# An audio tower on one core: layer norms centred by a product on TensorE, squared and copied by ScalarE, with the front's second half on bank y and a third buffer of products

## Chip, cores, metric

One core of a Trainium2 chip. The metric is the device time of one execution in microseconds, lower is better. The kernel before takes 776.43 us, the median of three executions (772.51 to 777.83).

## What is computed

Eight batches of 371 tokens with 128 channels run through a token layer and two layers of mixer and feed-forward. Every array stands transposed: channels on the 128 partitions, the tokens of a batch along the free dimension. Cut to what matters (all fp32):

```python
h = tok(x)                                   # 5-tap linear, relu, batch norm
h = h + ssm(layernorm(h))                    # the "front" and the "scan"
h = h + moe0(layernorm(h))                   # "experts": 2 of 8 per batch, gelu
h = h + attn(layernorm(h))                   # "attention"
h = h + moe1(layernorm(h))                   # "last layer": all 8, gated by top-k over tokens

def layernorm(x): return (x - x.mean(-1)) / sqrt(x.var(-1) + 1e-5)

def ssm(x):                                  # a second norm with gain and bias, then
    xn = (x - mu) * rsqrt(var + 1e-5) * ln_g + ln_b
    xi, z = split(xn @ W_in.T)
    xc = silu(conv4(xi) + conv_b)            # 256 channels: two halves
    dt, Bm, Cm = split(xc @ W_x.T); dt = softplus(dt @ W_dt.T + b_dt)
    for t: s = exp(dt[t] * A) * s + dt[t] * Bm[t] * xc[t]; y[t] = (s * Cm[t]).sum(states)   # 16 states
    return ((y + xc * D) * silu(z)) @ W_out.T
```

There are four norms a batch: that of the front (the norm of a norm, done as one), that of the experts, and two in the attention part (before the attention, called 3, and before the last layer, called 4). A norm runs along channels, that is along partitions, so its mean is a product on TensorE with a matrix of 1/128.

## The kernel before

The program is written engine by engine, with semaphores between them. A batch's scan has 16 units of two states each: for each unit ScalarE writes two decays exp(dt*A) into a ring of two PSUM areas (`decay_unit`, L838), VectorE scans them in place (`scan_unit`, L1082, two instructions) and multiplies the states by the rows of C into a buffer of products `read` (`times_c`, L1064). GpSimd computes the drive of each group of two units (L699) and adds a group's four products in two steps (L708, L710); TensorE sums the eight groups, four for each half of the channels, into bank y by a product with the identity (`add_group`, L1389 and L1391), and VectorE gates each half with silu(z) (`gate`, L1070). There are two buffers of products, so `times_c` of a group waits (`read_summed`) until the group two before it has been summed on y.

Around the scan the other work is woven. Turn n has 32 slots (two a unit) and holds the scan of batch n, the experts of n-1, the attention of n-2 and the front of n+1. The tables `FRONT_AT`, `EXPERTS_AT`, `ATTENTION_AT` (`_END_AT` and `_LAST_AT` for the last batches), `PAIRS_AT`, `SUM_AT`, `DRIVE_AT` and `GATED_AT` say after which slot each step is issued; they set nothing but the order on each engine, which runs its list strictly in that order. On ScalarE the decay of unit u+1 stands at slot 2u, and whatever is placed between two even slots stands between two decays; the ring lets ScalarE be only one unit ahead. Turns 2 to 6 have all four parts. Turn 7 has no front, and the first round of the top-k (`choice`) on VectorE. Turns 8 and 9 have no scan: they finish experts and attention, with parts of the last layer at `PARTS8_AT` and `PARTS9_AT`; the other parts of the last layer (64 in all) follow.

A norm before: TensorE forms the mean in PSUM (L1342, L1422, L1466, L1514), VectorE subtracts it (L1045, L1102, L1147, L1194), ScalarE squares the difference (L780, L853, L888), TensorE forms the variance (L1346, L1426, L1470, L1518), ScalarE takes Ln and Exp in place, VectorE multiplies (L1052, L1105, L1150, L1199). Each result of TensorE lies in a bank shared by its part: f for the front, a for the experts (with some tiles on f), p for the attention, y for the scan's sums. The second half of the front (conv L1365, gate product L1371, the activations L796 and L801) uses bank a, so the experts' first product (`A_OUT`, L1417) waits for the front's last read of it (L1414), and the front's for the experts of the batch before (L1364).

Of the kernel before, what the change touches and what calls it, by code (L numbers as in the profile page):

```python
# [34 lines left out]
def audio_tower(nc, x_t, tok_w, vec_in, conv_w, w_in, w_x, w_dt, w_out, gate_w, gate_b, moe0, qkv_w,  # L35
# [24 lines left out]
    with ExitStack() as ctx:  # L60
# [18 lines left out]
        mean_mat = sb("mean_mat", [P, P])  # L79
        ident = sb("ident", [P, P])  # L80
# [83 lines left out]
        hid1_low_own = [sb(f"hid1_low_own{k}", [P, 2 * TE]) for k in range(2)]  # L164
# [6 lines left out]

        first_phase = ExitStack()
# [17 lines left out]
        scan_area = first_sb("scan_area", [P, 4, GROUP * T])  # L190
        drive = [by_state(scan_area[:, i, :]) for i in range(2)]
        read = [by_state(scan_area[:, 2 + i, :]) for i in range(2)]
# [29 lines left out]
        sb("to_scan_area", [P, 728])  # L222
        low_areas = [a[:, :] for a in (hid1_low_front, hid1_low_b, *hid1_low_own)]
        hid1_low_wide = by_f(low_areas)
        hid1_low = [a[:, :, 0:T] for a in hid1_low_wide]

        weights_hi = sb("weights_hi", [P, 2 * E * 256])
        hi_areas = [sb(f"hid1_hi{k}", [P, 2 * TE])[:, :] for k in range(2)]
        sb("to_c_area", [P, 352])
# [54 lines left out]
        read_summed = signal("read_summed", NG, head=2)  # L284
# [59 lines left out]
        def grant(eng, s):  # L344
# [8 lines left out]
        PAIRS_END_AT = (7, 7, 8, 12, 13, 16, 25, 42)  # L353
        SUM_END_AT = (11, 14, 21, 26, 27, 29, 31, 35)
        GATED_END_AT = (20, 35)
# [5 lines left out]
        ATTENTION_AT = dict(mean3=0, center3=0, square3=0, var3=4, rs3=1, norm3=2, q=7, q_copy=2, k=4, k_copy=4, v=8,  # L361
                            v_copy=8, low=8, lowest=8, score=(12, 16, 20), top=(10, 12, 14), exp=(9, 13, 15),
                            scale=15, diag=15, turn=(21, 21, 21), turned=(15, 17, 14), attn=23, add=20, mean4=23,
                            center4=21, square4=23, var4=27, rs4=29, norm4=29, router=30, top4=30, exp4=28, prob4=30,
                            gates=30, gates_copy=30)
        EXPERTS_END_AT = dict(out=3, h1=5, mean=8, center=6, square=8, var=12, rs=13, norm=10, gate=16, top=14,
                              exp=16, pair=17, wcol=16, weigh=17, mix=18, up0=(18, 19, 20, 21),
                              gelu0=(16, 19, 19, 22), down0=26, add0=26, up1=(22, 22, 25, 25), gelu1=(17, 22, 23, 25),
                              down1=30, add1=30)
        ATTENTION_END_AT = dict(mean3=2, center3=0, square3=6, var3=3, rs3=8, norm3=3, q=6, q_copy=8, k=12, k_copy=8,  # L370
                                v=12, v_copy=8, low=25, lowest=13, score=(13, 16, 15), top=(3, 13, 12),
                                exp=(16, 16, 16), scale=17, diag=17, turn=(17, 18, 19), turned=(18, 18, 19), attn=20,
                                add=19, mean4=22, center4=24, square4=24, var4=26, rs4=26, norm4=25, router=30,
                                top4=27, exp4=27, prob4=27, gates=31, gates_copy=26)
        ATTENTION_LAST_AT = dict(mean3=0, center3=0, square3=0, var3=3, rs3=2, norm3=3, q=6, q_copy=5, k=7, k_copy=5,
                                 v=7, v_copy=8, low=34, lowest=5, score=(9, 12, 15), top=(8, 11, 12),
                                 exp=(10, 14, 14), scale=12, diag=15, turn=(16, 18, 19), turned=(16, 18, 19), attn=18,
                                 add=19, mean4=21, center4=22, square4=23, var4=24, rs4=24, norm4=25, router=28,
                                 top4=25, exp4=27, prob4=29, gates=30, gates_copy=30)
        CHOICE_AT = (10, 20, 20, 20, 24, 25, 25, 25, 26, 27, 31, 29, 29)  # L380
        PARTS8_AT = (10, 17, 17, 17, 17, 18, 18, 20, 22, 26, 26, 25, 31, 31)
        PARTS9_AT = (0, 0, 4, 6, 8, 9, 10, 12, 15, 16, 16, 16, 16, 18, 20, 22, 23, 25, 25, 29)
        SECOND_CHOICE_AT = (2, 2, 3, 5, 5, 5, 11, 13, 11, 13, 17, 22, 23)
        EARLY_RESULTS = 1
        CHOOSE_FROM = 34
        LONE_GATES = 20
        LAG = 3
# [598 lines left out]
        def _(dve):  # L986
# [53 lines left out]
            def front(b, i):  # L1040
                yield FRONT_AT["center"]
                if b < 2:
                    dve.wait_ge(tok_normed, B if b else 1)
# [622 lines left out]
```

## Time and profile before

| | before |
|---|---|
| median of three executions | 776.43 us |
| the profiled execution | 773.43 us |
| its span, first to last instruction | 771.6 us |
| busy: TensorE, VectorE, ScalarE, GpSimd | 595.0, 579.9, 505.0, 477.5 us |
| granted clock of TensorE, mean | 0.885 of full speed |

The profile is of one execution. Its page gives busy times, the chain that ended last, and groups of instructions by source line with what ended the idle time before them. Its views list single instructions in order of time (start, length, and in brackets the idle time of that engine before the instruction and who ended it), waits by line, and busy times by stretch. PE is TensorE, DVE VectorE, ACT ScalarE, POOL GpSimd. The first 52 us are the token layer and the front of batch 0; the turns 0 to 7 follow, of some 61 us from the second on; the last scan ends at 535 us, and the last layer, begun at 560 us, runs to the end.

### The profile page before, as it was taken

The numbers are of one execution on the slowest core, as the hardware profiler recorded it, in microseconds if no ns is written. First come the engines' busy times: TensorE is split into PE (matmuls) and PEld (weight loads), VectorE is DVE, ScalarE is ACT, GpSimd is POOL, SyncE is SP. The second block draws the span as 40 slices with busy tenths as digits, with TensorE's granted clock in tenths as the row PEclk, the third lists the DMA queues.
The fourth block names the chain that finished last, engine by engine and source line by source line (L and its number), as shares of the span: only waits on it lengthen the run. The fifth ranks groups of instructions, "written<-read, shape, count | busy, mean of one in ns | idle before, by whom it ended". The sixth has DMA issues, their size and how long they took to land. (4 is left out here: it accounts for less than half of the span.)

```text
span 771.6 us, 7592 instructions
## 1 busy us (share of the span) xinstructions
PE 595.0 (77%) x2128; PEld 379.0 (49%) x2128; DVE 579.9 (75%) x990; ACT 505.0 (65%) x937; POOL 477.5 (62%) x338
## 2 busy tenths in 40 slices
PE   6657456787778688768778776678699988969998
PEld 3323122344444344434344443334286868869897
DVE  2328988699879969978978979989453466558986
ACT  2266546757767857876776784444466788687675
POOL 0048997877768886886786796853443544543343
PEclk9777558799989989998998997767889998999999
DMA  6052521710730640441361171003010000010000
GB/s 152 0 206 116 211 105 48 286 40 3 265 117 3 210 172 1 174 170 40 105 238 41 56 277 54 29 27 120 10 56 11 12 2 1 0 42 9 11 12 21
DMA packets 17607, 66.57 MB, mean 86 GB/s; under 512 B 2822, under 2 KB 6430, under 8 KB 17502
## 3 DMA queue, kind: packets, MB, share of 16 engines
q1 hardware_dynamic: 17278, 65.87, 24.8%
q8 instruction: 17, 0.28, 0.1%
q10 hardware_dynamic: 288, 0.23, 0.1%
q14 instruction: 24, 0.20, 0.1%
HBM read 62.38 MB, written 2.18 MB: 84 GB/s over the span
## 5 line engine op out<-in xcount | busy, mean ns | idle before, releaser
L1082 DVE TENSOR_TENSOR_SCAN psum<-psum,scan_area 128x371 f32<-128x371 f32 x256 | 223.8, 919 | 54.5 <-ACT psum L838 33.7
L699 POOL TENSOR_TENSOR scan_area<-carried,b_area 128x1484 f32<-128x1484 f32 x63 | 193.2, 3072 | 22.0 <-DVE psum L1082 21.3
L838 ACT ACTIVATE psum<-carried,neg_a 128x371 f32<-128x371 f32 x256 | 134.6, 562 | 53.5 <-DVE scan_area L1064 53.4
L708 POOL TENSOR_TENSOR scan_area<-scan_area 128x742 f32<-128x742 f32 x64 | 96.0, 1501 | 85.6 <-DVE scan_area L1064 85.4
L1064 DVE TENSOR_TENSOR scan_area<-psum,c_area 128x742 f32<-128x742 f32 x128 | 118.4, 925 | 13.4 <-PE psum L1391 10.9
L1256 DVE TENSOR_TENSOR hid_g<-hid,psum 128x742 f32<-128x742 f32 x64 | 59.2, 926 | 52.7 <-ACT hid L950 25.2
L1535 PE MATMUL psum<-x_parts,weights_hi 128*128 128x372 f32 x256 | 84.9, 367 | 6.6 <-ACT gates_hl L938 4.3
L950 ACT ACTIVATE hid<-psum,vecs 128x371 f32<-128x371 f32 x128 | 66.1, 569 | 29.6 <-PE psum L1535 29.2
L1391 PE MATMUL psum<-scan_area,ident 128*128 128x371 f32 x128 | 64.3, 590 | 22.7 <-POOL scan_area L710 22.6
L1443 PE MATMUL psum<-xn,expert 128*128 128x371 f32 x128 | 53.6, 544 | 16.3 <-ACT hid L879 15.2
L710 POOL TENSOR_TENSOR scan_area<-scan_area 128x371 f32<-128x371 f32 x64 | 62.3, 973 | 5.0
L955 ACT ACTIVATE hid_hi<-hid_g 128x742 fp32r<-128x742 f32 x64 | 52.7, 824 | 8.2 <-DVE hid_g L1256 8.2
L1535 PEld LDWEIGHTS psum<-x_parts,weights_hi 128*128 128x128 f32 x256 | 49.9, 199 | 11.6 <-DVE hid_g L1256 4.4
L753 POOL TENSOR_TENSOR hid_low_own<-hid_g,hid_hi 128x371 fp32r<-128x371 f32 x32 | 29.4, 942 | 38.2 <-ACT hid_hi L955 38.2
L1391 PEld LDWEIGHTS psum<-scan_area,ident 128*128 128x128 f32 x128 | 28.0, 231 | 45.8 <-POOL scan_area L710 30.3
L1350 PE MATMUL psum<-front_area,w_conv 128*128 128x371 f32 x128 | 46.6, 521 | 5.0 <-ACT front_area L789 5.0
L879 ACT ACTIVATE hid<-psum,expert 128x371 f32<-128x371 f32 x64 | 35.8, 570 | 18.4 <-PE psum L1443 17.2
L1443 PEld LDWEIGHTS psum<-xn,expert 128*128 128x128 f32 x128 | 24.5, 210 | 43.2 <-ACT hid L879 31.6
L1535 PE MATMUL psum<-hid_hi,weights_hi 128*128 128x372 f32 x128 | 44.1, 344 | 0.8 <-DVE hid_low_own L1269 0.8
L1535 PE MATMUL psum<-x_parts,weights_low 128*128 128x372 f32 x128 | 44.3, 346 | 0.0
L1452 PE MATMUL psum<-hid,expert 128*128 128x371 f32 x128 | 43.3, 480 | 0.6
L1535 PE MATMUL psum<-hid_hi,weights_low 128*128 128x372 f32 x128 | 43.0, 336 | 0.0
(222 smaller groups left out, 1183.8 us busy)
## 6 DMA issues: line engine op xcount, KB each, us to landing
b_area<-b_dram SPq DMA_DIRECT2D x32, 742.0 KB, 6.3
c_area<-c_dram SPq DMA_DIRECT2D x32, 742.0 KB, 4.3
expert<-moe SPq DMA_DIRECT2D x16, 514.5 KB, 3.7
weights_raw<-moe_w SPq DMA_DIRECT2D x4, 512.0 KB, 5.5
x_area<-xn SPq DMA_DIRECT2D x8, 185.5 KB, 2.1
out<-out_sb SPq DMA_DIRECT2D x8, 185.5 KB, 1.9
x_area<-x_t SPq DMA_DIRECT2D x1, 562.5 KB, 7.1
x_area<-x_t SPq DMA_DIRECT2D x1, 561.0 KB, 9.3
```

Of the source, the lines that this page charges most:

```text
L699: pool.tensor_tensor(drive[g % 2], dtu[i][:, half:half + 1, :].to_broadcast([P, GROUP, T]), b_rows[:, GROUP * states:GROUP * (states + 1), ...
L708: pool.tensor_tensor(r[:, 0:2, :], r[:, 0:2, :], r[:, 2:4, :], ALU.add).then_inc(pairs_added.sem, 1)
L710: pool.tensor_tensor(r[:, 0, :], r[:, 0, :], r[:, 1, :], ALU.add).then_inc(pairs_added.sem, 1)
L838: act.activation(ring[u % 2][:, k, 0:T], dt[i][:, half, :], ACT.Exp, scale=neg_a[:, at:at + 1])\
L950: ins = act.activation(hid1[e % 2][:, f, :], banks[:, f, 0:T], ACT.Gelu, bias=vec(k))
L955: act.activation(hid1_hi[e % HID].bitcast(F32R), hid1_g[e % 2], ACT.Copy)\
L1064: dve.tensor_tensor(read[u // 2 % 2][:, UNIT * (u % 2):UNIT * (u % 2 + 1), :], ring[u % 2][:, :, 0:T], c_rows[:, UNIT * states:UNIT * (sta ...
L1082: ins = dve.tensor_tensor_scan(h, h, drive[u // 2 % 2][:, UNIT * (u % 2) + k, :], 0.0, ALU.mult, ALU.add)
L1256: dve.tensor_tensor(hid1_g[e % 2], hid1[e % 2], gate_rows[:, 0:T].unsqueeze(1).to_broadcast([P, 2, T]), ALU.mult)\
L1391: mm(y_bank[:, 0:T], ident[:, :], read[g % 2][:, 0, :], start=False, stop=last)\
L1443: mm(place[:, 0:T], w[:, W1_AT + P * m:W1_AT + P * (m + 1)], xn2[:, :], start=True, stop=True).then_inc(a_mm.sem, 1)
L1535: ins = mm(out, w.bitcast(F32R), x.bitcast(F32R), start=(start and k == 0), stop=(stop and k == 2))
```

## The change

A matrix `center_mat`, the identity less 1/128, is made by one more GpSimd instruction at the start. The first product of every norm takes it in place of the matrix of 1/128, so that PSUM holds the centred values. VectorE's subtraction is gone. ScalarE squares from PSUM, and copies the centred values from PSUM to SBUF behind it. (At batch 0 VectorE's normalisation of the other batches moves up, as it no longer stands behind a wait.)

The front's second half uses bank y instead of a. So its conv waits until the batch before the scanned one is gated (`y_gated_ready`), the first sum of each batch on y waits for the front's last read (`f_read`, F_Z + 2), and the experts' first product no longer waits for the front.

There are three buffers of products: `times_c` waits for the group three before it. The SBUF for it comes from moving two areas of the last layer. All tables of places are new.

```diff
+        center_mat = sb("center_mat", [P, P])
+        READS = 3
-        read_summed = signal("read_summed", NG, head=2)
+        read_summed = signal("read_summed", NG, head=READS)
-        DRIVE_AT = (27, 0, 5, 7, 8, 8, 14, 14)
-        PAIRS_AT = (4, 7, 8, 9, 13, 19, 32, 36)
-        SUM_AT = (9, 17, 21, 23, 26, 29, 36, 39)
-        GATED_AT = (20, 38)
+        DRIVE_AT = (18, 1, 2, 6, 7, 9, 16, 17)
+        PAIRS_AT = (4, 5, 7, 11, 16, 26, 30, 34)
+        SUM_AT = (13, 18, 18, 26, 28, 32, 36, 40)
+        GATED_AT = (23, 36)
-        FRONT_AT = dict(mean=0, center=0, square=0, var=5, rs=1, norm=2, xi0=7, xi1=7, silu=8, z0=11, z1=11, silu1=8,
-                        silu_z=8, bc=15, bc_copy=12, dt0=19, abs0=14, dt1=20, abs1=19, soft=19, dtu=20)
+        FRONT_AT = dict(mean=3, center=3, square=0, var=5, rs=1, norm=3, xi0=8, xi1=8, silu=8, z0=11, z1=11, silu1=8,
+                        silu_z=7, bc=12, bc_copy=10, dt0=14, abs0=14, dt1=22, abs1=19, soft=19, dtu=16)
-        EXPERTS_AT = dict(out=12, h1=10, mean=14, center=11, square=11, var=18, rs=13, norm=14, gate=20, top=15,
-                          exp=16, pair=18, wcol=25, weigh=21, mix=23, up0=(27, 27, 28, 28), gelu0=(24, 25, 23, 23),
-                          down0=25, add0=28, up1=(25, 28, 28, 28), gelu1=(25, 25, 24, 25), down1=29, add1=30)
+        EXPERTS_AT = dict(out=11, h1=10, mean=13, square=11, var=15, rs=12, norm=14, gate=21, top=15, exp=16, pair=18,
+                          wcol=23, weigh=21, mix=23, up0=(24, 24, 28, 29), gelu0=(24, 24, 24, 24), down0=27, add0=28,
+                          up1=(26, 30, 28, 30), gelu1=(24, 24, 22, 25), down1=30, add1=31)
...
-                                center4=24, square4=24, var4=26, rs4=26, norm4=25, router=30,
-                                top4=27, exp4=27, prob4=27, gates=31, gates_copy=26)
+                                square4=23, var4=25, rs4=30, norm4=24, router=28, top4=26, exp4=11, prob4=26,
+                                gates=31, gates_copy=30)
...
-        PARTS8_AT = (10, 17, 17, 17, 17, 18, 18, 20, 22, 26, 26, 25, 31, 31)
+        PARTS8_AT = (11, 16, 16, 16, 17, 18, 20, 20, 31, 31, 31, 30, 30, 30)
...
+            pool.wait_ge(ident_step, 3)
+            pool.tensor_scalar(center_mat[:, :], ident[:, :], 1.0 / P, None, ALU.subtract).then_inc(ident_step, 1)
...
-                wait(act, f_read, b, F_MEAN + 1)
-                act.activation(f_square, f_centered, ACT.Square).then_inc(f_squared.sem, 1)
+                wait(act, f_mm, b, F_MEAN + 1)
+                act.activation(f_square, f_bank[:, 0:T], ACT.Square).then_inc(f_squared.sem, 1)
+                act.activation(f_centered, f_bank[:, 0:T], ACT.Copy).then_inc(f_read.sem, 1)
...
-                wait(dve, f_mm, b, F_MEAN + 1)
-                dve.tensor_tensor(f_centered, cols(tok_y, b), f_bank[:, 0:T], ALU.subtract)\
-                   .then_inc(f_read.sem, 1)
...
-                    wait(dve, read_summed, b, u // 2 - 1)
+                    wait(dve, read_summed, b, u // 2 + 1 - READS)
...
-                mm(f, mean_mat[:, :], cols(tok_y, b), start=True, stop=True).then_inc(f_mm.sem, 1)
+                mm(f, center_mat[:, :], cols(tok_y, b), start=True, stop=True).then_inc(f_mm.sem, 1)
...
-                if b >= 3:
-                    wait(pe, a_read[0], b - 2, 0)
-                conv(1, a_bank[:, 0:T])
+                if b >= 2:
+                    wait(pe, y_gated_ready, b - 2, 2)
+                conv(1, y_bank[:, 0:T])
...
                     wait(pe, y_gated_ready, b, half)
+                    if half == 0 and b + 1 < B:
+                        wait(pe, f_read, b + 1, F_Z + 2)
                     mm(y_bank[:, 0:T], diag_d[:, half, :], xc[i][:, half, :], start=True, stop=False)
...
                 wait(pe, y_gated_ready, b, 2)
-                if b + 2 < B:
-                    wait(pe, f_read, b + 2, F_Z + 2)
                 place = tile(A_OUT)
```

The norms of the experts and of the attention are edited as the front's is. In the tables that the diff leaves out, the same keys go (the centres) and the other places move by a few slots.

## Rows read from the trace of the kernel before

**Rows 1.** Page, part 1: busy time, share, instructions of each engine.

```profile
PE 595.0 (77%) x2128; PEld 379.0 (49%) x2128; DVE 579.9 (75%) x990; ACT 505.0 (65%) x937; POOL 477.5 (62%) x338
```

**Rows 2.** Stretches: length, then busy PE, PEld, DVE, ACT, POOL, clock, DMA.

```profile
51.90:113.25 61.35, 32.37 (x61) 15.49 (x62) 53.46 (x65) 32.50 (x59) 57.26 (x33) 0.59 0.47 173
...
297.69:359.31 61.62, 47.89 (x154) 25.81 (x153) 52.37 (x89) 44.71 (x88) 46.97 (x27) 0.94 0.34 120
...
480.34:541.66 61.32, 44.35 (x109) 22.87 (x109) 56.26 (x115) 27.22 (x56) 32.49 (x20) 0.75 0.16 55
541.66:602.81 61.15, 51.43 (x212) 38.10 (x212) 26.34 (x51) 38.98 (x73) 26.02 (x37) 0.89 0.08 24
```

**Rows 3.** Groups by line: count, busy us, mean ns, idle before and releaser.

```profile
L1102 DVE TENSOR_TENSOR e_centered<-h,psum 128x371 f32<-128x371 f32 x8 | 4.3, 541 | 2.3 <-PE psum L1422 2.3
...
L1194 DVE TENSOR_TENSOR a_centered<-tok_y,psum 128x371 f32<-128x371 f32 x8 | 4.2, 527 | 0.9 <-PE psum L1514 0.9
...
L806 ACT ACTIVATE front_area<-psum 128x371 f32<-128x371 f32 x8 | 3.7, 460 | 0.0
```

**Rows 4.** Waits of DVE from 236.26 to 420.65 us: total, times, longest.

```profile
DVE psum L1082 <- ACT psum L838: 15.2, 3, 5.1
DVE scan_area L1064 <- PE psum L1391: 2.6, 4, 0.8
DVE h L1098 <- PE psum L1417: 2.2, 3, 0.8
DVE front_area L1045 <- PE psum L1342: 1.9, 3, 0.6
```

**Rows 5.** Timeline of a steady turn, around the experts' gelus: start, length.

```profile
325.96 0.50 ACT L888 ACTIVATE a_square<-a_centered 128x371 f32<-128x371 f32 x1
...
328.01 1.06 ACT L838 ACTIVATE psum<-carried,neg_a 128x371 f32<-128x371 f32 x2 [0.30 <-DVE scan_area L1064]
...
329.09 1.28 ACT L879 ACT_TABLE_LOAD   x1
...
337.62 2.06 ACT L838 ACTIVATE psum<-carried,neg_a 128x371 f32<-128x371 f32 x4
...
338.29 1.76 DVE L1082 TENSOR_TENSOR_SCAN psum<-psum,scan_area 128x371 f32<-128x371 f32 x2 [5.05 <-ACT psum L838]
```

**Rows 6.** The same turn's seam: norm 3 and the front's norm.

```profile
346.49 1.57 PE L1466 MATMUL psum<-h,mean_mat 128*128 128x371 f32 x2 [0.99 <-ACT gates_t L927]
...
348.75 0.51 ACT L888 ACTIVATE a_square<-a_centered 128x371 f32<-128x371 f32 x1 [1.45 <-DVE a_centered L1147]
...
350.33 1.18 PE L1470 MATMUL psum<-a_square,mean_mat 128*128 128x371 f32 x2
...
353.45 1.06 ACT L838 ACTIVATE psum<-carried,neg_a 128x371 f32<-128x371 f32 x2
```

**Rows 7.** Timeline of DVE in the prologue and in turn 1.

```profile
28.91 0.54 DVE L1045 TENSOR_TENSOR front_area<-tok_y,psum 128x371 f32<-128x371 f32 x1 [1.93 <-PE psum L1342]
...
105.07 0.93 DVE L1064 TENSOR_TENSOR scan_area<-psum,c_area 128x742 f32<-128x742 f32 x1 [2.08 <-PE psum L1391]
...
117.77 0.93 DVE L1064 TENSOR_TENSOR scan_area<-psum,c_area 128x742 f32<-128x742 f32 x1 [1.32 <-PE psum L1391]
...
121.30 0.54 DVE L1098 TENSOR_TENSOR h<-tok_y,psum 128x371 f32<-128x371 f32 x1 [0.93 <-PE psum L1417]
```

**Rows 8.** Timeline: first sum on y, front's last read, product before group 3.

```profile
362.26 0.79 PE L1391 MATMUL psum<-scan_area,ident 128*128 128x371 f32 x2
...
364.63 1.10 ACT L801 ACTIVATE carried<-psum 128x371 f32<-128x371 f32 x2 [0.52 <-PE psum L1355]
...
367.82 0.92 DVE L1064 TENSOR_TENSOR scan_area<-psum,c_area 128x742 f32<-128x742 f32 x1
```

**Rows 9.** Timeline of ACT in turn 8: table loads around the last router.

```profile
603.42 1.28 ACT L923 ACT_TABLE_LOAD   x1
...
606.89 1.28 ACT L950 ACT_TABLE_LOAD   x1
```

More of the change, by code:

```diff
@@ L189, in audio_tower @@
         tok_w_sb = b_area[:, 0:3 * P].rearrange("p (k o) -> p k o", k=3)
-        scan_area = first_sb("scan_area", [P, 4, GROUP * T])
+        scan_area = first_sb("scan_area", [P, 2 + READS, GROUP * T])
         drive = [by_state(scan_area[:, i, :]) for i in range(2)]
-        read = [by_state(scan_area[:, 2 + i, :]) for i in range(2)]
+        read = [by_state(scan_area[:, 2 + i, :]) for i in range(READS)]
         c_area = first_sb("c_area", [P, STATES * T])
@@ L366, in audio_tower @@
[L366 to L373, printed above, removed]
-                                top4=27, exp4=27, prob4=27, gates=31, gates_copy=26)
@@ L375, in audio_tower @@
[L375 to L379, printed above, removed]
@@ new lines, in audio_tower @@
+        ATTENTION_AT = dict(mean3=3, square3=0, var3=5, rs3=1, norm3=2, q=7, q_copy=3, k=8, k_copy=4, v=11, v_copy=8,
+                            low=11, lowest=9, score=(12, 14, 17), top=(10, 12, 14), exp=(9, 12, 15), scale=15,
+                            diag=15, turn=(23, 23, 23), turned=(15, 17, 18), attn=24, add=20, mean4=24, square4=22,
+                            var4=27, rs4=28, norm4=29, router=31, top4=30, exp4=29, prob4=30, gates=31, gates_copy=30)
+        EXPERTS_END_AT = dict(out=5, h1=6, mean=8, square=9, var=12, rs=12, norm=7, gate=14, top=15, exp=16, pair=16,
+                              wcol=16, weigh=17, mix=18, up0=(18, 19, 20, 23), gelu0=(18, 20, 20, 21), down0=27,
+                              add0=25, up1=(23, 23, 24, 25), gelu1=(21, 21, 25, 23), down1=29, add1=26)
@@ new lines, in audio_tower @@
+        ATTENTION_END_AT = dict(mean3=0, square3=8, var3=2, rs3=9, norm3=2, q=8, q_copy=9, k=11, k_copy=10, v=11,
+                                v_copy=7, low=10, lowest=16, score=(13, 14, 11), top=(4, 9, 11), exp=(13, 13, 14),
+                                scale=13, diag=15, turn=(15, 18, 19), turned=(17, 18, 20), attn=20, add=25, mean4=24,
+                                square4=23, var4=25, rs4=30, norm4=24, router=28, top4=26, exp4=11, prob4=26,
+                                gates=31, gates_copy=30)
@@ new lines, in audio_tower @@
+        ATTENTION_LAST_AT = dict(mean3=0, square3=0, var3=3, rs3=3, norm3=3, q=6, q_copy=6, k=8, k_copy=6, v=8,
+                                 v_copy=6, low=16, lowest=18, score=(9, 11, 13), top=(8, 11, 14), exp=(10, 14, 3),
+                                 scale=11, diag=14, turn=(16, 17, 18), turned=(15, 17, 18), attn=20, add=20, mean4=21,
+                                 square4=23, var4=25, rs4=24, norm4=24, router=28, top4=25, exp4=28, prob4=29,
+                                 gates=31, gates_copy=31)
@@ L486, in audio_tower, with read_of @@
         router_exp = p_bank[:, 3 * E:6 * E].rearrange("p (s e) -> p s e", s=3)
+        def read_of(b, g):
+            return read[(NG * b + g) % READS]
         def a_done(eng, b, n):
@@ L1370, in front @@
                 wait(pe, f_read, b, F_XI + 2)
-                gates(1, a_bank[:, 0:T])
+                gates(1, y_bank[:, 0:T])
                 yield FRONT_AT["bc"]
```

70 lines of the change are left out of this document (27 added, 43 removed).

## The prediction

> **What bounds the kernel now.** Read the page's busy times first [rows 1]. TensorE and VectorE are busy for three quarters of the span, ScalarE and GpSimd for some 65%: no engine is full over the whole, so the stretches have to be read one by one. I cut the span at VectorE's gates of a batch's second half, one cut a turn [rows 2]. In turns 0 and 1 GpSimd is busy for 57.26 of 61.35 us: drives and pair sums set the pace, and VectorE follows. In a steady turn VectorE is busy for 52.37 of 61.62 us, ScalarE for 44.71, TensorE for 47.89. Turn 7 is VectorE's (56.26 of 61.32, with the top-k). In turn 8 TensorE is the busiest (51.43 of 61.15).
>
> Next, VectorE's waits in three steady turns [rows 4]. The longest is the same in each turn: 15.2 us in three waits, 5.05 us each, for a decay from ScalarE. The others are small: 2.6 us for a buffer of products, 2.2 for the experts' first product, 1.9 for the front's mean, all in three turns.
>
> Then the timeline around that long wait [rows 5]. ScalarE writes one pair of decays at 328.01, loads the gelu table at 329.09, runs eight gelus and a second load, and writes the next decays at 337.62. The ring holds two units, so VectorE runs dry and scans again at 338.29. Between the squaring at 325.96 and those decays ScalarE is idle only for the 0.30 us and short waits for TensorE between gelus. So the steady turn closes through ScalarE: whatever VectorE saves ahead of 328.01 buys only what ScalarE can follow.
>
> Last, the seam of the turn [rows 6]. Norm 3's mean starts on TensorE at 346.49; the square is done at 349.26 (348.75 + 0.51), but its variance starts at 350.33, because TensorE's list holds the front's mean and a sum in front of it. Ln and Exp of both norms follow, and the decay behind them starts at 353.45. The seam is TensorE's chain at 1.18 to 1.57 us a product; the subtraction is a side branch of it.
>
> **The change, part by part.** *Removed from VectorE:* 32 subtractions, in four groups of eight of 527 to 541 ns [rows 3]: 32 x 0.534 = 17.1 us, 2.1 us a turn. *Added to ScalarE:* 32 copies from PSUM. The row of the same form is the front's copy at 460 ns [rows 3]: 14.7 us, 1.8 us a turn. The square changes its source from SBUF to PSUM; the trace has none from PSUM, and the bounds are 460 ns (that copy) and the 0.50 us of the square now [rows 5]: I take no change. The mean's product keeps its size, so TensorE gains nothing and loses nothing. GpSimd's one new instruction, on 128x128, runs while the inputs load.
>
> *Prologue.* Batch 0's first norm is a plain chain, and its subtraction stands in it: 28.91, 0.54 us [rows 7]. The square now follows the product, and the copy runs beside the variance. Minus 0.5 us. The bounds are nothing and a little more than that 0.54, with the hop between the engines.
>
> *Turns 0 and 1.* There are no attention and few gelus yet, so ScalarE (32.50 of 61.35 us) has room, and VectorE's waits are for sums: 2.08 and 1.32 us for a buffer of products and 0.93 us for the experts' product [rows 7]. The third buffer takes the first two. The third goes because the experts' product stands ahead of the front's gate products now, and no longer waits for them. With two subtractions (1.07 us) that is 2.08 + 1.32 + 0.93 + 1.07 = 5.4 us. GpSimd must allow it: in the stretch to 113.25 it is idle for 4.1 us, and only the 2.08 and one subtraction fall in there; the new order also lets it issue two drives before the first sums. I take minus 5.4; bounds 0 and minus 5.4.
>
> *Steady turns, 2 to 6.* On VectorE's side a turn holds 2.13 us of subtractions and (2.6 + 2.2 + 1.9)/3 = 2.2 us of waits that go [rows 4]: minus 4.4 us if VectorE alone set the pace. It doesn't, in three places.
> - Seam: TensorE's order (means, a sum, variance) is kept, and so is the time of the decay behind it. VectorE arrives early and waits for Exp instead: what it saved becomes a wait at its multiplication L1150.
> - Experts' norm: their mean now stands behind the front's next product and the first sum on y. Its result comes when the subtraction's result did, ScalarE has one copy more, which fills a short wait of ScalarE's for a score's bias.
> - Norm 4: square, copy, mixing, decay, gelus: the copy's 0.46 us stands ahead of the decay that was at 328.01. The new places return about as much, as the last turned block of the attention is copied behind a decay (turned=17, 18 for 17, 17), where ScalarE waited for TensorE.
> I take 0 us a turn. The bounds are minus 4.4 (nothing of the ScalarE path matters) and plus 1.8 (every copy on the path, 4 x 0.46). In five turns: minus 22 to plus 9.
>
> A rule bears on this. The Trainium skill, "Perfetto Trace Analysis", section Optimizing Scalar/DVE Operations, says that work either engine can do may well go to ScalarE where VectorE is saturated. By it the sum would have the 22 us; the trace has VectorE idle for 5.05 us of every steady turn, for ScalarE [rows 4], and by that it has none. The rule is the first rival below.
>
> Another speaks against the change: the Trainium skill, "ScalarE: Activation LUTs", section Rules for kernel authors, wants simple elementwise work on VectorE and not on ScalarE. Here the two cost nearly the same (0.46 against 0.53 us, [rows 3]); what counts is the queue that they stand in.
>
> *Front on y.* The front's last read of its second half ends at 365.73 (364.63 + 1.10); VectorE needs the first sum on y when the product at 367.82 is done, at 368.74 [rows 8]. That is 3.0 us, and the first sum takes two products of 0.79 us each, one for the skip and one for the group: 1.4 us are left. Cost nothing, as long as that holds. Queued behind TensorE's new wait for the gate are the second conv, the experts' product and everything later on TensorE.
>
> *Turn 7.* VectorE is the bound, ScalarE has room (27.22 of 61.32, [rows 2]), and three subtractions go: minus 1.6 us; bounds 0 and minus 1.6.
>
> *Turns 8 and 9.* ScalarE's list of turn 8 changes sets less often: Ln, Exp and the router's copy of batch 6 stand together at 30, ahead of the gelus of parts 7 to 12 at 31. Before, gelus at 26 split them, and two loads of 1.28 us stand around the router's Exp [rows 9]. Both go: minus 2.6 us; bounds 0 (TensorE sets that pace anyway) and minus 4 (with the norms' shorter chains). The parts are issued later, in a burst, which could give it back. The copies of the last five norms I count as hidden by TensorE's 51.43 us; uncovered they cost 5 x 0.46 = 2.3.
>
> *Sum:* 0.5 + 5.4 + 0 + 1.6 + 2.6 = 10.1 us less. The profiled execution, 773.43, becomes 763.3. It lies 3.0 us under the median of the three; put on the median, 776.43 becomes 766.3.
>
> **The rivals.**
> - *VectorE sets the pace of the steady turns after all* (by the skill's rule above): all 4.4 us of five turns come out, and 766.3 becomes 744. For it: 85% busy there, the highest of the engines. Against it: the 5.05 us wait that is the same in every turn, and the seam.
> - *The early gain is all that stays, and ScalarE's copies cost.* Two of the four copies of a steady turn stand on its path (norm 4's and the experts'), 2 x 0.46 x 5 = 4.6 us, and the last layer's burst gives the 2.6 back: 766.3 + 7.2 = 773.5, no change. For it: ScalarE is full from 325.96 to 338.29. Against it: the turned block's new place.
> - *Bank y is late: slower.* The front's second half now waits for the gate, and the next batch's first sum for the front; TensorE's list is in order. If the front's last read slips by more than the 1.4 us that are left, VectorE stalls at the product of group 3. One unit late, 1.76 + 0.92 = 2.68 us, in each of seven fronts is 18.8 us: 776.43 - 10.1 + 18.8 = 785. For it: only 1.4 us. Against it: the gate is issued one unit earlier than before (slot 36 for 38).
>
> **How the numbers follow.** About 1% (7.8 us) is what a measurement of this kernel can tell from no change: under 768.7 is faster, over 784.2 slower. The forecast has a chance of 0.50, with a range of its own from 758 to 773; of it 0.38 lie under 768.7. The first rival has 0.18, the second 0.20, the third 0.12, of which 0.09 lie over 784.2. So faster 0.38 + 0.18 = 0.56; slower 0.09; same 0.12 + 0.20 + 0.03 = 0.35. The range of 8 in 10 leaves out half of the first rival and most of the third: 748 to 782.
>
> **What would show it.** The profile after should have L1045, L1102, L1147 and L1194 gone, 32 copies of some 0.46 us on ScalarE, and VectorE's busy time near 563 us. The turns up to 172 us should be some 6 us shorter. Wait of VectorE for a decay: still near 5 us a turn, and a new wait of about 2 us at its multiplication behind norm 3's Exp; steady turns still near 61.5 us. Two table loads less in turn 8. What would make the prediction wrong: steady turns of 57 us (first rival), or a wait of the product before group 3 for a sum on y in each turn (third).

## The result and the profile after

The kernel after takes 765.57 us, the median of four executions (765.05 to 765.84); the kernel before, run beside it, 776.69 us (772.51 to 777.83). The ratio on record is 0.9881, 95% interval 0.9843 to 0.9919 (the two medians alone give 0.9857): faster by 1.2%, where 766.3 us was forecast. The profiled executions are only 8.0 us apart, 771.6 to 763.6 us of span; what the medians' larger distance may come from stands in the last section.

To see where the 8 us are, I cut both traces at the last product (`times_c`, L1064 before, L1068 after) of each batch. The first row is the time up to that of batch 0, a turn the time from one batch's to the next, the end the rest of the span.

| us | before | after | difference | forecast |
|---|---|---|---|---|
| prologue and turn 0 | 98.92 | 97.62 | -1.30 | |
| turn 1 | 60.46 | 56.09 | -4.37 | with the row above: -5.9 |
| turn 2 | 62.83 | 63.80 | +0.97 | 0 |
| turns 3, 4, 5, 6 | 61.41, 61.45, 61.95, 61.00 | 60.85, 61.00, 61.55, 61.23 | -1.18 in all | 0 |
| turn 7 | 68.38 | 64.47 | -3.91 | -1.6 |
| the end | 235.20 | 236.99 | +1.79 | -2.6 |
| sum | 771.6 | 763.6 | -8.0 | -10.1 |

Part 1 of the page of the kernel after, beside [rows 1]: VectorE 13 us less, ScalarE and TensorE more.

```profile
PE 602.7 (79%) x2128; PEld 387.4 (51%) x2128; DVE 566.6 (74%) x958; ACT 511.6 (67%) x967; POOL 477.5 (63%) x339
```

Stretches of the kernel after (length, then busy PE, PEld, DVE, ACT, POOL, granted clock, DMA): turn 4, turn 7 and the end. Turn 4 answers to the second line of [rows 2].

```profile
278.36:339.36 61.00, 51.87 (x153) 28.66 (x153) 50.66 (x85) 45.77 (x93) 46.87 (x27) 0.86 0.35 121
462.14:526.61 64.47, 42.89 (x121) 21.43 (x121) 60.37 (x114) 35.10 (x73) 40.01 (x23) 0.85 0.19 65
526.61:763.60 236.99, 207.34 (x1015) 174.74 (x1015) 149.35 (x264) 164.23 (x283) 100.06 (x117) 0.94 0.05 15
```

The same cuts of the kernel before, turn 7 and the end:

```profile
468.02:536.40 68.38, 49.19 (x123) 25.09 (x121) 62.52 (x117) 33.73 (x69) 39.50 (x23) 0.75 0.18 61
536.40:771.60 235.20, 206.09 (x1013) 174.75 (x1010) 150.23 (x268) 164.79 (x280) 100.11 (x117) 0.94 0.05 15
```

In a steady turn TensorE is busy for 51.87 us where it was 47.89 [rows 2], with the same work: the granted clock is 0.86 and not 0.94. This the prediction did not have. Groups of the kernel after that answer to [rows 3] and [rows 9]: two lines at which one table load each fell away (eight and two before), and the copies.

```profile
L959 ACT ACT_TABLE_LOAD x7 | 9.0, 1283 | 0.1
...
L897 ACT ACTIVATE a_centered<-psum 128x371 f32<-128x371 f32 x16 | 7.5, 472 | 0.0
...
L787 ACT ACTIVATE front_area<-psum 128x371 f32<-128x371 f32 x8 | 3.8, 475 | 0.0
L861 ACT ACTIVATE e_centered<-psum 128x371 f32<-128x371 f32 x8 | 3.8, 475 | 0.0
...
L932 ACT ACT_TABLE_LOAD x1 | 1.3, 1283 | 0.0
```

VectorE's waits in turn 4 of the kernel after (total, times, longest), beside [rows 4], which hold three turns:

```profile
DVE psum L1086 <- ACT psum L845: 3.7, 2, 3.3
DVE tok_y L1187 <- PE psum L1502: 2.7, 1, 2.7
DVE y_gated L1074 <- PE psum L1385: 1.5, 1, 1.5
DVE xn L1148 <- ACT psum L903: 0.9, 1, 0.9
```

The waits for a buffer, for the experts' product and for the front's mean are gone, as forecast, and that for a decay is smaller. Two new ones stand for TensorE: 2.7 us for the attention's product, 1.5 us for the sum ahead of the gate. TensorE's clock in that turn, in stretches of 3 us (columns as above):

```profile
302.36:305.36 3.00, 2.42 (x8) 1.06 (x6) 3.00 (x5) 2.97 (x8) 3.00 (x2) 1.00 0.01 3
305.36:308.36 3.00, 1.08 (x6) 0.40 (x5) 2.85 (x14) 2.25 (x7) 3.00 (x2) 1.00 0.00 0
308.36:311.36 3.00, 2.42 (x12) 2.08 (x12) 2.97 (x5) 1.56 (x4) 2.53 (x3) 0.73 0.50 141
...
314.36:317.36 3.00, 3.00 (x5) 1.78 (x6) 1.33 (x2) 2.91 (x6) 2.92 (x3) 0.50 0.97 301
...
320.36:323.36 3.00, 3.00 (x6) 1.68 (x5) 2.10 (x3) 2.93 (x9) 2.86 (x3) 0.50 0.04 15
323.36:326.36 3.00, 2.99 (x10) 1.48 (x9) 2.35 (x4) 2.81 (x5) 2.44 (x1) 0.99 0.94 297
```

and of the kernel before, the same work in its turn 4:

```profile
310.62:313.62 3.00, 1.18 (x4) 0.30 (x2) 2.96 (x6) 2.97 (x9) 2.99 (x2) 1.00 0.07 15
313.62:316.62 3.00, 2.27 (x11) 1.40 (x12) 2.88 (x13) 1.63 (x6) 3.00 (x2) 1.00 0.00 0
316.62:319.62 3.00, 1.84 (x14) 1.46 (x13) 2.97 (x5) 2.01 (x5) 1.70 (x2) 1.00 0.70 211
```

Both are sparse there, but in the kernel after the clock goes to its lower level, 1.2 GHz, from about 310 to 323 us. What runs at half speed is, above all, the attention's product: 4.08 us, where the kernel before takes 2.14 (at 320.51 us). The timeline of TensorE in the kernel after (start, length):

```profile
308.35 0.94 PE L1496 MATMUL psum<-diag,probs 128*128 128x128 f32 x6 [1.13 <-ACT diag L923]
309.86 1.65 PE L1496 MATMUL psum<-diag,probs 128*128 128x128 f32 x6 [0.58 <-ACT probs_t L928]
...
314.30 4.08 PE L1502 MATMUL psum<-probs_t,v_sb 128*128 128x371 f32 x6
```

### The profile page after: what moved, and what is told of

It reads as the page before. It is cut to its first block and busy times, and to the rows that moved or that the text cites. A ratio compares the mean times of both kernels' runs of the same rounds, so it can differ in the third digit from the quotient of the medians.

```text
span 763.6 us, 7587 instructions
## 1 busy us (share of the span) xinstructions
PE 602.7 (79%) x2128; PEld 387.4 (51%) x2128; DVE 566.6 (74%) x958; ACT 511.6 (67%) x967; POOL 477.5 (63%) x339
## 5 line engine op out<-in xcount | busy, mean ns | idle before, releaser
L1068 DVE TENSOR_TENSOR scan_area<-psum,c_area 128x742 f32<-128x742 f32 x128 | 118.5, 926 | 3.5 <-issue 0.5
L1385 PE MATMUL psum<-scan_area,ident 128*128 128x371 f32 x128 | 59.0, 559 | 16.5 <-POOL scan_area L716 16.5
L1496 PE MATMUL psum<-diag,probs 128*128 128x128 f32 (+1 forms) x144 | 29.8, 360 | 16.7 <-ACT diag L923 9.7
```

The source lines that it names most:

```text
L1068: dve.tensor_tensor(read_of(b, u // 2)[:, UNIT * (u % 2):UNIT * (u % 2 + 1), :], ring[u % 2][:, :, 0:T], c_rows[:, UNIT * states:UNIT * (s ...
L1385: mm(y_bank[:, 0:T], ident[:, :], read_of(b, g)[:, 0, :], start=False, stop=last)\
```

## The experiments

The theories after the result: **clock**, that the change would have shortened the steady turns, and a new stretch at half clock took it back; against **ScalarE**, the prediction's, that they close through ScalarE's list whatever VectorE and TensorE do. Beside these: what each part does alone, what the copies cost, and what the tables of the last turns did. "Before" is the kernel before on the same chip, whose medians were 773.29 (experiments 1 to 4), 772.92 (5 to 8), 774.77 (9 to 11) and 776.67 us (12).

**1. Two sums into the gaps.**

```diff
-        SUM_AT = (13, 18, 18, 26, 28, 32, 36, 40)
+        SUM_AT = (13, 18, 22, 23, 28, 32, 36, 40)
...
-                        silu_z=7, bc=12, bc_copy=10, dt0=14, abs0=14, dt1=22, abs1=19, soft=19, dtu=16)
+                        silu_z=7, bc=12, bc_copy=10, dt0=14, abs0=14, dt1=21, abs1=19, soft=19, dtu=16)
...
-                            diag=15, turn=(23, 23, 23), turned=(15, 17, 18), attn=24, add=20, mean4=24, square4=22,
+                            diag=15, turn=(22, 22, 23), turned=(15, 17, 18), attn=24, add=20, mean4=24, square4=22,
```

> The changed kernel (765.6 us), with two sums on y moved in TensorE's list: the sum of group 2 from slot 18 to 22, ahead of the turned blocks, and that of group 3 from 26 to 23, between the second and the third block (the blocks one slot earlier, the second dt product at 21). In the changed kernel TensorE is sparse from 305 to 310 us of a steady turn and the granted clock then is 0.5 from 310 to 323; the attention's product and the gate's sum come late, and VectorE waits 2.7 and 1.5 us for them. Theory clock: with the sums in the gaps the clock stays up, both waits shrink below 1 us, ScalarE still holds the turn, so of the 4.2 us some 2 to 3 come out per turn: turns of 58.5 instead of 61.0 us, five of them 12 us, time about 753. Rival ScalarE: the clock costs nothing, as the waits only move to the decays: turns of 61.0, time 765 to 767.

754.78 us, ratio 0.9766 (0.9724 to 0.9809). The profiled execution is the slowest of the five, 759.15 us. In it turns 3 to 6 take 59.97, 59.28, 59.04, 58.16 us, at a granted clock of 0.91 to 0.97 for 0.86, and both waits are gone. This speaks for the clock, but here order and clock change together.

**2. Idle products, no order changed.**

```diff
+        FILL = (4, 2, 2)
...
                     yield places["turn"][s]
+                    if b < B - 2:
+                        for _ in range(FILL[s]):
+                            mm(f_bank[:, 384:512], ident[:, :], ident[:, :], start=True, stop=True)
```

> The changed kernel with eight idle products (identity by identity, 128 columns, into an unused part of a bank, read by nobody) on TensorE: four ahead of the first turned block, two ahead of each of the others, in the batches of the steady turns. No order is changed. Theory clock: the stretch at half clock from 310 to 323 us of each steady turn goes or shrinks, the wait for the attention's product falls from 2.7 to under 1 us, the turn from 61.0 to about 59: time about 755. If the order of the sums is what counts and not the clock: no gain, the filler delays the blocks by up to 0.9 us, time 766 to 770.

750.38 us, ratio 0.9724 (0.9673 to 0.9774). Turn 4, and VectorE's waits in it:

```profile
273.51:331.49 57.98, 48.22 (x169) 27.28 (x169) 50.55 (x85) 45.64 (x93) 46.87 (x27) 0.97 0.38 128
```

```profile
DVE psum L1087 <- ACT psum L846: 5.2, 2, 4.9
DVE xn L1149 <- ACT psum L904: 0.6, 1, 0.6
```

TensorE has sixteen more instructions and is busy for 3.6 us less. Both waits for it are gone and the turn is 57.98 us for 61.00. Nothing but work that nobody reads was added, and the granted clock of the turn went from 0.86 to 0.97, so the clock is shown as the cause. And 57.98 is 3.5 us under the 61.45 of the kernel before, while the wait for a decay is as long as it was (5.2 and 5.05 us [rows 5]). Savings ahead of that wait do come out of the turn.

Where they pass on is seen in ScalarE's waits, in turn 4 of the kernel before

```profile
ACT a_square L888 <- DVE a_centered L1147: 1.4, 1, 1.4
...
ACT psum L892 <- PE psum L1470: 1.3, 1, 1.3
ACT e_square L853 <- DVE e_centered L1102: 0.9, 1, 0.9
...
ACT front_area L780 <- DVE front_area L1045: 0.7, 1, 0.7
```

and of this kernel:

```profile
ACT a_square L897 <- PE psum L1459: 0.9, 1, 0.9
...
ACT psum L902 <- PE psum L1463: 0.3, 1, 0.3
```

In the kernel before ScalarE waited 3.0 us a turn for the subtractions themselves, and 1.3 for norm 3's variance behind one. Of these 4.3 us 1.2 are left. Over the turn ScalarE is idle for 4.3 us less (16.7 to 12.3) and busy for 0.9 us more, which makes the 3.5.

**3. The centring alone, in the old order** (the kernel before with the norms' edits of the diff, nothing else).

> The kernel before (776.7 us) with the centring alone changed (product with the identity less 1/128, square and copy on ScalarE, no subtraction on VectorE); the old places, the front on bank a, two buffers. My theory: the prologue's 0.5, the early turns' two subtractions 1.1 and turn 7's 1.6 us come out, the steady turns stay at 61.4 or grow by up to 0.9 where a copy stands ahead of a decay: 772 to 777, about 774. Rival, VectorE sets the pace: 2.1 us in each of seven turns, 762. Rival, the copies cost: 4.6 us more than the first case, 778.

769.59 us, ratio 0.9954 (0.9926 to 0.9982): 3.7 us less than before, for the 2.7 of my theory, but not by its steps. Turn 1 is 59.70 us, turns 3 to 6 are 62.14, 61.10, 61.19, 62.11, turn 7 is 68.43. The 1.6 us of turn 7 did not come. In turn 1 the subtractions that went became a longer wait for a buffer, 5.2 us where the kernel before has 3.4:

```profile
DVE scan_area L1065 <- PE psum L1380: 5.2, 3, 2.5
```

**4. The third buffer alone, in the old order** (the kernel before with three areas, their places and `read_summed` one later).

> The kernel before (776.7 us) with a third buffer of products alone (and the places in SBUF that make room for it); everything else as before. My theory: the waits of 2.1 and 1.3 us for a buffer in turns 0 and 1 go, the 0.9 us a turn in the steady turns goes on VectorE but comes back as wait for a decay: 773.3, steady turns 61.4. Rival, VectorE sets the pace: 3.4 and five times 0.9 us, 769. Rival, GpSimd sets the early turns: no change, 776.

771.01 us, ratio 0.9959 (0.9929 to 0.9990): 2.3 us less, for the 3.4 of my theory. Turn 0 ends 1.9 us earlier, turn 1 is 60.20 us, turns 3 to 6 are 61.29, 61.36, 61.89, 61.01. Steady turns as I expected. In turn 1 no buffer is waited for, but the experts' product is, by 3.3 us where it was 0.9:

```profile
DVE h L1103 <- PE psum L1422: 3.3, 1, 3.3
```

So in turn 1 each edit alone gives most of its gain to another wait: the centring to one for a buffer, which the third buffer takes away, and the third buffer to one for the experts' product, which the front on y takes away. All together made 4.37 us; bank y and the new places were not run alone.

**5. The old tables for turns 8 and 9** (the kernel after; `EXPERTS_END_AT`, `ATTENTION_END_AT`, `ATTENTION_LAST_AT`, `PARTS8_AT`, `PARTS9_AT`, `SECOND_CHOICE_AT` as before, `out=4`).

> The changed kernel (765.6 us) with the tables of places that turns 8 and 9 use (experts and attention of the last batches, the first 34 parts of the last layer, the second choice) as they were before; the experts' first product of turn 8 at slot 4 in place of 3. In the changed kernel the stretch from the last product of the scan to the end is 237.0 us, in the kernel before 235.2. Theory: the new tables cost these 1.8 us, through the late burst of parts: stretch 235.0, time 763.7. The prediction's own step (two table loads less pay 2.6 us): the old tables bring them back, 768. Rival: the end is TensorE's last layer, whatever the tables: 765.6.

765.0 us, ratio 0.9873 (0.9799 to 0.9947). The end is 2.5 us shorter than with the new tables:

```profile
528.97:763.50 234.53, 205.47 (x1015) 173.02 (x1015) 148.81 (x264) 166.53 (x285) 100.01 (x117) 0.94 0.05 15
```

The time shows none of it, since this execution came 2.4 us later to the last product (1.7 of it before its first scan). So the two table loads did not pay, and the prediction's step falls; what the new tables cost I leave to experiment 12.

**6. The subtraction back on VectorE** (the kernel after with the norms as before; `center=11`, `center3=0`, `center4=22`, the front's at 0; in turns 8 and 9 as before).

> The changed kernel (765.6 us) with the centring undone alone: the mean by the matrix of 1/128, VectorE subtracts, ScalarE squares from SBUF and copies nothing; third buffer, bank y and all new places stay, the subtractions stand where the squares and means now stand. Theory: the prologue 0.5, turns 0 and 1 some 1.0, turn 7 1.6 us longer, the steady turns take the 2.1 us in their 3.7 us of waits for a decay: 61 to 62 us, time about 769 to 771. Rival, VectorE sets the pace: 2.1 us more in each of seven turns, 781. Rival, the copies on ScalarE cost as much as the subtractions: 766.

783.44 us, ratio 1.0116 (1.0040 to 1.0192), which is the size that the rival gave. But not as it gave it: turns 3 to 6 are 65.37, 60.58, 65.64, 60.58 us, with one and the same list. Turns 4 and 5:

```profile
285.66:346.24 60.58, 47.04 (x153) 25.38 (x153) 51.98 (x90) 44.69 (x89) 46.93 (x27) 0.97 0.34 122
346.24:411.88 65.64, 52.42 (x153) 29.09 (x153) 52.07 (x89) 44.73 (x89) 47.41 (x27) 0.87 0.32 113
```

VectorE, ScalarE and GpSimd do the same work in both. The clock, 0.97 or 0.87, is 5 us. Turn 1 is 59.95 and turn 7 68.21 us, 3.9 and 3.7 more than with the centring, and the end is 3.9 us longer; in turn 1 3.2 us of it is a wait for the experts' mean, whose place suits the new norm.

**7. Each copy twice in the steady turns.**

```diff
+            def again(bank):
+                if spare_count[0]:
+                    act.wait_ge(spare_done, spare_count[0])
+                act.activation(spare_copy[:, :], bank[:, 0:T], ACT.Copy).then_inc(spare_done, 1)
+                spare_count[0] += 1
...
+                    if b < 5:
+                        again(p_bank)
                     act.activation(a_centered[:, :], p_bank[:, 0:T], ACT.Copy).then_inc(p_read.sem, 1)
```

> The changed kernel (765.6 us) with each ScalarE copy of the centred values made twice in the steady turns (the first into an area that nobody reads), 0.47 us each, four a turn, five turns: 9.4 us more on ScalarE. If all four copies stand on the path: 775. Theory: only that of norm 4, which stands ahead of the decays and gelus, and perhaps the experts': 0.5 to 0.9 us a turn, 768 to 770. If the copies are hidden: 766.

770.29 us, ratio 0.9947 (0.9910 to 0.9984). Turns 3 to 6 are 62.11, 61.85, 62.74, 61.58 us, on average 0.9 more, of 1.9 added by the copies' own length (ScalarE's busy time grew by 1.5). VectorE's waits in four turns:

```profile
DVE psum L1100 <- ACT psum L855: 19.2, 8, 5.2
...
DVE xn L1162 <- ACT psum L917: 6.3, 4, 2.2
```

That is 4.8 us a turn for a decay and 1.6 behind norm 3's Exp, where the kernel after has 3.7 and 1.1 in the same four turns. About half of the copies' time is on the path, at the low clock that this kernel has (0.85 to 0.89). The rival's price (two of four) was right; which copies they are this does not show.

**8. A sum out of the seam** (experiment 2 with `SUM_AT[5]` 31 for 32).

> The kernel with eight idle products a batch (750.4 us), and in it the sum of group 5 on y one slot earlier (31 for 32), so that TensorE does it ahead of the router's product and not behind the gates' transposes, at the head of the seam. In that kernel the seam's products still run at half clock (mean 1.39 for two halves) after TensorE stood idle for 0.8 and 2.0 us. Theory: the seam is TensorE's chain, so the sum's 0.6 to 1.2 us come out of it in five steady turns: 3 to 6 us, 745 to 747. Rival: ScalarE's decays close the turn: 750.

755.53 us, ratio 0.9754 (0.9681 to 0.9827): not better than experiment 2, the expectation fell; turns 3 to 6 are 59.66, 58.72, 58.80, 59.62 us, some 1.2 more. The seam in TensorE's timeline:

```profile
335.60 0.49 PE L1524 MATMUL psum<-ident,r_prob 128*8 128x128 f32 x3 [1.99 <-DVE r_prob L1206]
336.95 1.60 PE L1459 MATMUL psum<-h,center_mat 128*128 128x371 f32 x2 [0.86 <-DVE h L1141]
338.35 1.44 PE L1335 MATMUL psum<-tok_y,center_mat 128*128 128x371 f32 x2
```

The mean of norm 3 comes 1.35 us after the transposes, for 1.83 with the sum between them, but now it waits for VectorE's residual sum. And the half clock (0.50 from 337 to 339 us) falls on both means, 1.60 and 1.44 us for 1.39 and 0.79 in experiment 2: the sum had stood where the slow stretch was.

**9. Experiment 6 with the idle products** (and the experts' mean at 12).

> The kernel with the subtractions back on VectorE (all else as changed; its steady turns alternate between 60.6 us with the clock up and 65.5 us with it down), with the eight idle products a batch, and the experts' mean one slot earlier (12 for 13), where VectorE waited 1.2 us for it. With the centring on TensorE and the same idle products a steady turn is 58.0 us. Theory: the clock stays up in all turns, none is longer than 61, they are 59.5 to 60.6; then the centring is worth 1.5 to 2.6 us a steady turn once the clock holds, and the time is 764 to 769. Rival (the prediction's step that VectorE's savings buy nothing in the steady turns): 58.0 to 58.5 us, time 753 to 756.

772.78 us, ratio 0.9960 (0.9930 to 0.9991). Turns 3 to 6 are 60.25, 60.72, 60.83, 61.07 us: none is long. Turn 4:

```profile
279.09:339.81 60.72, 48.92 (x169) 27.17 (x169) 52.12 (x90) 44.68 (x89) 46.94 (x27) 0.97 0.35 122
```

Against 57.98 us of experiment 2, at the same clock, the centring is worth 2.7 us a steady turn, more than its 2.1 us of subtractions. ScalarE waits for them again, 3.3 us in this turn:

```profile
ACT a_square L895 <- DVE a_centered L1154: 1.6, 1, 1.6
...
ACT a_square L895 <- DVE a_centered L1201: 1.1, 1, 1.1
...
ACT front_area L787 <- DVE front_area L1052: 0.6, 1, 0.6
```

This holds for these tables, which were made for the new norm; places that suit the subtraction were not looked for. In turn 1, which has no idle products, the subtractions cost nothing, 56.16 us for 56.34 in experiment 2:

```profile
98.28:154.44 56.16, 38.17 (x98) 20.01 (x98) 47.44 (x68) 36.88 (x66) 50.71 (x30) 0.81 0.37 131
```

The whole time is 4 us over my range: turn 2 is 64.40 us, and the end 244 us for 237 with subtractions at the places that I gave them there.

**10. Idle products at the seam too.**

```diff
                 yield places["gates"]
+                if b < B - 3:
+                    for _ in range(SEAM[1]):
+                        mm(y_bank[:, 384:512], ident[:, :], ident[:, :], start=False, stop=False)
```

(eight here, and in the same way three ahead of the router's product)

> The kernel with eight idle products a batch (750.4 us), with eleven more at the seam, into unused columns of bank y and read by nobody: three ahead of the router's product, eight ahead of the gates' transposes, where TensorE stands idle for 0.8 and 2.0 us before the clock falls. Theory: norm 3's mean, the front's mean and the sum between them run at full clock, the seam is 1.0 to 1.5 us shorter, steady turns 56.5 to 57 for 58.0, time 743 to 746. Rival: ScalarE's list and VectorE's residual sum set the seam, not TensorE: 58.0, time 750.

745.01 us (744.46 to 746.31), ratio 0.9623 (0.9564 to 0.9681). Turn 4 runs at full clock throughout, 57.28 us; the wait behind norm 3's Exp is gone. Somewhat less per turn than expected (57.3 for 56.5 to 57).

```profile
271.52:328.80 57.28, 49.55 (x192) 29.14 (x191) 50.48 (x85) 45.67 (x93) 46.91 (x27) 1.00 0.37 129
```

**11. Norm 4's copy on VectorE** (experiment 2; the copy behind the square, at slot 22, by VectorE).

> The kernel with eight idle products a batch (750.4 us), with norm 4's copy of the centred values on VectorE (behind the square, at slot 22) and not on ScalarE in the batches of the steady turns. Doubling all copies cost 0.9 us a turn of 1.9 added. Theory: norm 4's is one of the two that count: ScalarE's chain of copy, mixing, decays and gelus is 0.47 us shorter, VectorE has room (it waits 5 us a turn for the decays behind): 57.5 us a turn, time 747 to 748. Rival, VectorE's 0.53 us counts instead: 58.5 us, 753. Rival, neither: 750.

749.37 us, ratio 0.9671 (0.9613 to 0.9729); turns 3 to 6 are 58.11, 58.09, 58.02, 58.05 us, as in experiment 2. Either norm 4's copy is not one of the two that count, or VectorE's 0.53 us made up for it; the run can't tell which.

**12. Experiments 10 and 5 together.**

> The kernel with the nineteen idle products a batch (745.0 us, span 743.2), with the old tables of turns 8 and 9. From the last product of the scan to the end the changed kernel takes 237.0 us, with the old tables 234.5, the kernel with the idle products 237.1. Theory: the new tables of the last turns cost 2.5 us, whatever stands ahead: 234.5 again, time 742.5. Rival: the 2.5 us were the phase in which that one run came into the last layer: 237, time 745.

746.26 us (743.53 to 749.05), ratio 0.9629 (0.9562 to 0.9696). In the profiled execution, 743.53 us, the end is 3.1 us shorter than the 237.12 of experiment 10:

```profile
507.66:741.70 234.04, 204.24 (x1015) 172.17 (x1015) 148.81 (x264) 166.56 (x285) 100.01 (x117) 0.95 0.05 15
```

In both profiles the old tables of the last turns make the end 2.5 to 3.1 us shorter; in the medians it doesn't show, as two of the four executions took 748 to 749 us, at a granted clock of 0.917 and 0.918 for 0.926 and 0.931. Experiments 10 and 12 can't be told apart; both beat the kernel after, whose ratio is 0.9881.

## Why the prediction was right, and where it was not

The forecast, 766.3 us, is 0.7 us from the median. The step of turns 8 and 9 missed outright, others were off in size or in what covers them, and that of the steady turns came out at its number for another reason. That the sum hit is in part luck: turn 7 came out 2.3 us better than its term and the end 4.4 us worse, and of the two profiled executions, from which the terms were read, the second is 2.1 us slower than the 763.3 that they added up to.

**Turns 0 and 1: right but for a microsecond.** -5.9 with the prologue, -5.67 measured, of which 1.0 is an earlier start (VectorE normalises batch 0 at 25.52 us for 26.50; in the experiments this lies between 25.68 and 27.40, so I count it as chance). In turn 1 the wait for a buffer is down to 0.3 us, that for the experts' product is gone. The first three terms, 2.08 + 1.32 + 0.93 = 4.33 us, are about the 4.37 measured. The fourth, 1.07 us for two subtractions, is the microsecond that failed: with them back on VectorE turn 1 takes no more time (experiment 9). New there, and in no forecast, are two waits of 1.9 us together for the sum ahead of the gate.

**Prologue: half right.** "The copy runs beside the variance" is wrong: the variance is written to the bank that the copy reads, so it waits for the copy. ScalarE and TensorE of the kernel after:

```profile
28.04 0.47 ACT L787 ACTIVATE front_area<-psum 128x371 f32<-128x371 f32 x1
...
28.66 1.57 PE L1338 MATMUL psum<-front_area,mean_mat 128*128 128x371 f32 x2 [1.03 <-ACT front_area L787]
```

From the end of the mean to the variance it is 1.04 us, before it was 1.25: 0.2 us, not 0.5.

**Steady turns: the right number, the wrong reason.** Zero was forecast, -0.21 us in five turns came. I held that the turn closes through ScalarE, because the wait for a decay is 5.05 us in every turn [rows 4, 5], and that VectorE's savings would fill a longer wait. Experiment 2 refutes the second part: the wait stayed at 5.2 us and the turn fell by 3.5. A wait that is the same in every turn is a fixed piece of the chain (ScalarE's gelus and two table loads after VectorE has let it go); it hides a saving only if it grows by it. And the subtraction was no "side branch": the square in [rows 6] shows ScalarE idle for 1.45 us until it was done, and over the norms it was 3.0 us a turn. So the marks that I had set missed: the wait for a decay went down to 3.7 us and not on at 5, that behind Exp is 0.9 and not 2. The first rival had the sign, and nearly the size: 4.4 us a turn by its sum, 3.5 measured. Its mechanism, VectorE alone setting the pace, is not what the runs show, as VectorE still waits 5.2 us for a decay; the saving comes out where ScalarE no longer waits for a subtraction. Nor do its two terms hold one by one: of the 3.5 us the centring is worth 2.7 (2.13 by the sum), and 0.7 are left for the waits (2.2 by the sum), from 61.45 us to the 60.72 of experiment 9, at clocks of 0.94 and 0.97. The rule that it was drawn from, in the Trainium skill, "Perfetto Trace Analysis", section Optimizing Scalar/DVE Operations (moving some work to ScalarE may make sense where VectorE is saturated), agrees with the trace in its direction once the clock is held: 2.7 us a turn (experiments 2 and 9).

What ate it is a term that neither I nor a rival had. In the new order a sum no longer stands ahead of the turned blocks, TensorE is sparse between 305 and 310 us, the clock falls, and the attention's product and the sum behind it make VectorE wait for 2.7 and 1.5 us: 3.0 us a turn (61.00 to 57.98). Experiment 1, which puts sums back there, shows the order behind it.

**Copies: length right, cover wrong.** A copy is 472 to 475 ns long, for 460. But records of one engine overlap (in the fence above the copy at 28.04 begins before a square of 0.48 us, begun at 27.66, has ended), so lengths do not add up to busy time: in a steady turn ScalarE gained 0.9 us and VectorE lost 1.8, where the forecast had 1.8 and 2.1, and VectorE's total is 566.6 us, not near 563. "Two of the four stand on its path" was a rival's; experiment 7 gives it. The variance that waits for the copy is one place of it, as in the prologue.

**Third rival: no.** The product before group 3 waits for no sum in any steady turn, so the 1.4 us held. Its neighbour, the sum ahead of the gate, is late (1.5 us), but with the clock held this wait is gone from the steady turns.

**Turn 7: sign right, size off.** -1.6 was forecast, -3.91 came. VectorE's busy time fell by 2.15 us, the rest is waits for a decay and for a buffer that I had not counted. How much of it is the clock's is not shown: it was granted at 0.85 in this turn, for 0.75 before, and experiment 1, with the centring too, has 66.52 us at 0.78. With the idle products turn 7 is 62.72 us, and 65.53 with the subtractions (experiments 2 and 9), at clocks of 0.91 and 0.86: the centring and the clock are worth 2.8 there. Alone, in the old order and at 0.70, the centring brings nothing (experiment 3).

**Turns 8 and 9: wrong.** -2.6 was forecast for two table loads, +1.79 came. Both loads are gone, as forecast. But with Ln, Exp, the router's Exp and its copy side by side, ScalarE has nothing to do between them. After:

```profile
585.32 0.19 ACT L932 ACTIVATE psum<-r_cent 128x24 f32<-128x24 f32 x1 [1.94 <-DVE r_cent L1197]
587.88 0.47 ACT L936 ACTIVATE gates_t<-psum 8x371 f32<-8x371 f32 x1 [2.36 <-PE psum L1520]
```

Before:

```profile
604.91 0.19 ACT L923 ACTIVATE psum<-r_cent 128x24 f32<-128x24 f32 x1 [0.21 <-DVE r_cent L1205]
606.40 0.47 ACT L927 ACTIVATE gates_t<-psum 8x371 f32<-8x371 f32 x1 [1.29 <-PE psum L1528]
```

4.30 us of idle time for 1.50: what the loads gave (2.57 us), the waits took (2.80), and the next parts' gelus stand behind. That this is what undid the gain was not tested by itself. That the tables of these turns cost the end 2.5 to 3.1 us is shown in the two profiles; which row of them does it was not tried.

## What to carry to other kernels

A wait that is the same length in every turn is no proof that the turn closes there: ask whether a saving elsewhere makes it longer, and if not, the saving comes out. When an order on TensorE is rearranged, look at the granted clock of each stretch in both traces, not only at waits: a sparse stretch can be paid for in the products after it, and a few idle products into unused columns can be worth more than the change (here 3.0 and then 0.7 us of a 61 us turn). A table load that is saved by putting a chain's steps side by side can buy nothing: look whether the engine then stands idle between them.

## What was not expected of the hardware

In turn 4 of the kernel after, TensorE was idle for 1.13 us at most at a time in the sparse stretch before its clock fell. In that of the kernel before it stood idle for 2.04 us at once, and the clock stayed up:

```profile
313.84 0.20 PE L1429 MATMUL psum<-gate_w_sb,pooled 128*1 128x8 f32 x2 [2.04 <-DVE xn L1105]
```

The Trainium skill, "TensorE: Matmul & The Clock Gate", section Why this matters for your kernels, warns of long idle gaps between bursts of products. In these two traces it came out the other way round: the clock fell after several short gaps and stayed up over the longer one, so here the longest gap alone does not tell whether it falls.

Whether it falls can hang on next to nothing: experiment 6 has it in every second turn, with the same instructions. The kernel before shows this between executions. Of the 52 that ran beside the experiments, 18 had a mean granted clock of 0.893 and took 770.7 to 772.6 us, and ten had 0.870 and took 779.1 to 780.3. The kernel after had 0.868 in all four, within 0.8 us. This can be why the profiled executions are 8.0 us apart and the medians 11.1: the profile of before is one at 0.885, and beside the experiments times near its median (775.97 to 776.97 us) came with 0.874. The clocks of the other executions of that first run are not on record, so it stays an inference.
